# A two-layer attention and FFN kernel: layer 1's products and the scaling of its quantised weights move from setup into attention 0's steps, and loads are issued in order of first use

## Chip, cores and metric

One core of one Trainium2 chip runs the program. The metric is device time in microseconds (us) of one execution; the profile's span, from the first to the last instruction, is a little shorter than that.

## What is computed

The input x is 8 batches of 512 rows of 256 columns, with a context of 64 rows per batch. There are two layers, each an attention over the context and a feed-forward net (FFN):

```
x = x + attention0(layernorm(x), ctx)     # softmax attention, output product Wo
x = x + ffn0(layernorm(x))                # shared GEGLU expert + 1 of 8 experts per row
x = x + attention1(layernorm(x), ctx)     # softmax attention, no output product
x = x + ffn1(layernorm(x))                # quantised: w_gate, w_up, w_down to integers

attention:  softmax((x Wq + bq)(ctx Wk + bk)^T / 16) (ctx Wv + bv)
quantised w:  s = max|w| per row / 127;  q = clip(round(w / s), -128, 127)
```

What depends on the weights and the context alone is made once. For an attention these are the key products folded into the query weights (`score_w`, `score_b`: a row of x times `score_w` gives its scores) and the values (`value_o`; in layer 0 with Wo folded in). For ffn1 these are the integer weights, transposed, in bf16 (`gateT`, `upT`, `downT`), and their scales.

## The kernel before

The program is written by hand, engine by engine: one block each for SyncE (L334, DMA issues), GpSimd (L422), TensorE (L603), ScalarE (L943) and VectorE (L1174). Each engine runs its block in order, and semaphores tie the blocks together. Nothing is planned by a scheduler: the order of the lines is the order of each engine's work. `end_phase` (L125) makes every engine wait for all others; setup, attention 0, the shared expert, the routed experts and so on are such phases. 5 names matter in what follows: P = 128 partitions, KC = 2 chunks of 128 columns, TB = 4 row tiles per batch, B = 8 batches, M2 = 6 chunks of ffn1's 704 inner columns.

**Setup** (until `setup_done`) does the following.
- SyncE issues the loads in this order (L336 to L352): the context, seven 256x256 weights, five bias columns and five other small ones, w_gate, w_up, w_down, and last all of x (4 MB) in one transfer. Then it zeroes a DRAM buffer (L356) and places the values (L362): four DMAs, two per layer, that put the odd and the even batches into `value_o`.
- GpSimd makes constants, then loads the three pieces (1 MB each) of the shared expert's weights through its own queue (L451) and splits each into a high and a low part (L459, L461; 128x2048 elements each). The split is `split_piece`. At the end comes the first rstd, the inverse square root of batch 0's variance (L475).
- TensorE waits for all seven weights, transposes the context and four weights (L642, L646), makes keys and values of both layers (L612, the helper `product`), the score weights of both layers, and the values of both layers. Between these it transposes the integer weights (`turn_quantised`, L626 and L633). At the end it spreads w_down's scales over a row (L678).
- ScalarE copies results out of PSUM (L958 to L977), among them the transposed integer weights (`copy_quantised`, L949 and L953), and loads a function table for one sigmoid (L975).
- VectorE scales the quantised weights (`quantise_weights`, L1226; per tensor: maximum L1238, scale L1239, inverse L1240, multiplication L1241, clip L1242, rounding L1244, one part for five chunks and one for the last 64 rows), takes the first batch's layernorm (`first_stats`, `first_rows`; L1186, L1193, L1199), and adds the value biases (L1264).

**Attention 0** is a loop in steps s = -1 to 8, the same on every engine (`skewed`, L105): each step works on batch f = s+1 up to its softmax, on b = s from its probabilities to the sum with x, and on h = s-1 from its second layernorm to the router's logits. TensorE's order in a step is: transpose the probabilities of b (L701), transpose the normalised rows of f (L711), half of b's output (L612), scores of f (L735, L740), transpose the second normalised rows of h (L748), the other half of b's output, the logits of h (L612). VectorE's order is: statistics of f+1, second normalisation of h (L1199), sum of b's first half (L1278), the maximum and difference of f's scores (L1295, L1298), normalisation of f+1, the softmax's rest (L1312 to L1316), sum of b's second half, statistics of b (L1186 to L1193). GpSimd does only the rstd of each statistics (L475). ScalarE copies between, and its logits copy (L1044) ends a step. SyncE stores the transposed rows of h (L370).

A step's first wait in step 0 shows the manner of the code:

```
                if n == 0 and isinstance(s, int) and s == 0:
                    pe.wait_ge(sem("values_placed"), 16 * 4)
                stages = [(turn_probs, b), (turn_rows, f)]
```

Of the kernel before, what the change touches and what calls it, by code (L numbers as in the profile page):

```python
# [26 lines left out]
ds = bass.ds  # L27
# [29 lines left out]
def build(nc, x, ctx_tokens, Wq0, bq0, Wk0, bk0, Wv0, bv0, Wo0, bo0, w1s, w2s, w3s, W1, W2, W3, Wg,  # L57
# [105 lines left out]
    gate_s = keep("gate_s", [P, M2], F32)  # L163
    up_s = keep("up_s", [P, M2], F32)
# [46 lines left out]
    here = region(half_ring, stage_at)  # L211
    value_pair = [here(f"value_pair{n}", [P, B // 2, C], F32) for n in range(2)]
    ctxT = here("ctxT", [P, KC, B * KV], F32)
    raw = {n: here(f"raw_{n}", [P, KC, C], F32) for n in ("q0", "k0", "v0", "o0", "q1", "k1", "v1")}
    turned = {n: here(f"turned_{n}", [P, KC, C], F32) for n in ("k0", "v0", "q1")}
    keyT = [here(f"keyT{n}", [P, KC, B * KV], F32) for n in range(2)]
    valT0 = here("valT0", [P, KC, B * KV], F32)
    bias_col = here("bias_col", [P, 5, KC], F32)
    zeros = here("zeros", [P, C], F32)
    ctx_sb = value_pair[0]  # L220
    bo_row = here("bo_row", [P, C], F32)
    bv_row = here("bv_row", [P, C], F32)
    diag = turned["k0"][:, :, 0:P]
    here = region(arena_at, limit)
    raw_gate = here("raw_gate", [P, M2, C], F32)
    raw_up = here("raw_up", [P, M2, C], F32)
    raw_down = here("raw_down", [P, KC, I2], F32)
    q_bf = here("q_bf", [P, M2 * C], BF16)
    w_inv = here("w_inv", [P, 3, M2], F32)
# [12 lines left out]
    here = region(arena_at, arena_at + 16 * 1024)  # L242
    xn2T = here("xn2T", [P, KC, SEQ], F32)
    xn3 = xn2
    here = region(arena_at + 16 * 1024, limit)
    logits = here("logits", [P, TILES, E], F32)


    here = region(stage_at + 3072, arena_at)
# [69 lines left out]
    small = (("q0", Wq0), ("k0", Wk0), ("v0", Wv0), ("o0", Wo0), ("q1", Wq1), ("k1", Wk1), ("v1", Wv1))  # L319
# [15 lines left out]
    def _(sp):  # L335
        sp.dma_start(ctx_sb[:, :, :], chunks(ctx_tokens)).then_inc(sem("ctx_loaded"), 16)  # L336
        for name, w in small:
            sp.dma_start(raw[name][:, :, :], chunks(w)).then_inc(sem("weights_loaded"), 16)
        with nc.allow_non_contiguous_dma(reason="bias columns, a few bytes"):
            for n, b in enumerate(biases):  # L340
                sp.dma_start(bias_col[:, n, :], b.rearrange("(k p) -> p k", p=P)).then_inc(sem("small_loaded"), 16)
            sp.dma_start(Wg_sb[:, :, :], chunks(Wg)).then_inc(sem("small_loaded"), 16)
            sp.dma_start(bo_row[:, :], bo0.partition_broadcast(P)).then_inc(sem("small_loaded"), 16)
            sp.dma_start(bv_row[:, :], bv1.partition_broadcast(P)).then_inc(sem("small_loaded"), 16)
            sp.dma_start(clips[:, 0:1], clip_x.partition_broadcast(P)).then_inc(sem("small_loaded"), 16)
            sp.dma_start(clips[:, 1:2], clip_down.partition_broadcast(P)).then_inc(sem("small_loaded"), 16)
        whole = (M2 - 1) * P
        for dst, w in ((raw_gate, w_gate), (raw_up, w_up)):
            sp.dma_start(dst[:, 0:M2 - 1, :], chunks(w[0:whole, :])).then_inc(sem("quant_loaded"), 16)
            sp.dma_start(dst[0:LAST2, M2 - 1, :], w[whole:I2, :]).then_inc(sem("quant_loaded"), 16)  # L350
# [3 lines left out]
        sp.wait_ge(sem("zeros_made"), 1)  # L354
        sp.wait_ge(sem("piece_loaded0"), 16 * 2)
        sp.dma_start(rows_dram.rearrange("(b p) c -> p b c", p=P),  # L356
                     zeros[:, :].unsqueeze(1).to_broadcast([P, SORTED, C])).then_inc(sem("rows_zeroed"), 16)

        for n in range(2):
            sp.wait_ge(sem("values_dve"), n + 1)  # L360
            for odd in range(2):
                sp.dma_start(value_o[n][:, :, :].rearrange("k (p o) c -> k p o c", o=2)[:, :, odd, :],  # L362
                             value_pair[n][odd * KV:(odd + 1) * KV, :, :]).then_inc(sem("values_placed"), 16)
        sp.wait_ge(sem("rows_zeroed"), 16)
        end_phase(sp, "setup_done")

# [5 lines left out]
        sp.wait_ge(sem("rows_stored"), 16 * B)  # L372
        end_phase(sp, "attend0_done")
# [49 lines left out]
    def _(pool):  # L423
# [6 lines left out]
        pool.memset(zeros[:, :], 0.0).then_inc(sem("zeros_made"), 1)  # L430
# [38 lines left out]
        split_piece(0, 2, 0, 32, 3)  # L469
        pool.wait_ge(sem("piece_split"), 3)  # L470
# [133 lines left out]
    def _(pe):  # L604
# [10 lines left out]
        def turn_quantised(n):  # L615

            pe.wait_ge(sem("w_quant"), n + 1)
            if n > 0:
                pe.wait_ge(sem("w_copied"), n)
            if n < 2:  # L620
                q = q_bf[:, :].rearrange("p (m c) -> p m c", m=M2)
                for k in range(KC):
                    bank = ps[:, 6 + k, :].bitcast(BF16)
# [3 lines left out]
            else:  # L627
                q = q_bf[:, 0:KC * I2].rearrange("p (k i) -> p k i", k=KC)
# [22 lines left out]
        for n, w in enumerate((turned["k0"], raw["k1"], turned["v0"])):  # L651
            for m in range(KC):
                ins = product(ps[:, 2 * n + m, :], [(w[:, k, m * P:(m + 1) * P], ctxT[:, k, :]) for k in range(KC)])
# [926 lines left out]
```

## Time and profile before

| | us |
|---|---|
| runs of the kernel before | 1099.01, 1105.03, 1115.78; median 1105.03 |
| the profiled execution, its own time | 1100.61 |
| its span | 1098.6 |
| setup, until TensorE's first transposes of attention 0 | 73.59 |
| attention 0, until SyncE's first issue behind it | 73.59 to 205.36 |
| TensorE busy over the span | 976.2 (89%) |
| VectorE, ScalarE, GpSimd busy over the span | 542.4, 388.2, 429.6 |

All durations of the trace come from that one execution, and starts are counted from the start of its span. In the rows PE is TensorE, PEld its weight loads, DVE is VectorE, ACT is ScalarE, POOL is GpSimd and SP is SyncE. A q behind an engine's name (SPq, POOLq) is its queue of DMA issues. PEclk is the clock that TensorE was granted, as a share of 2.4 GHz: 0.50 is 1.2 GHz. A group x4 of the timeline lasts from its first start to its last end.

### The profile page before, as it was taken

Reading aid. Unit: us, or ns where it says so; the run is one execution under the profiler, and the core shown is the slowest. Engines: PE = TensorE matmul, PEld = TensorE weight load, DVE = VectorE, ACT = ScalarE, POOL = GpSimd, SP = SyncE. Lnnn points to the kernel's source line nnn. Section 1 sums busy time; section 2 is a strip of 40 time slices with the busy share of each in tenths; the row PEclk is TensorE's granted clock in tenths of the full one; section 3 lists DMA queues with packets and bytes.
Section 4 is the critical chain, followed back from the end, with each engine's and each line's share of the span. In section 5 each row is a group of like instructions: output and inputs, shape, how many; then the busy total and the mean of one; then the engine's idle time right before and its main releaser. Section 6 shows DMA issues by size and latency. Waiting matters only on the chain.

```text
span 1098.6 us, 17715 instructions
## 1 busy us (share of the span) xinstructions
PE 976.2 (89%) x5419; PEld 776.7 (71%) x5433; DVE 542.4 (49%) x1037; ACT 388.2 (35%) x648; POOL 429.6 (39%) x248
## 2 busy tenths in 40 slices
PE   3679999599999997999999999999989879877764
PEld 2256776488788886888888888888878756632233
DVE  0856773273663343333332333333326559838987
ACT  1132222232232332233233233233223246757585
POOL 6501110037730004472388944765048242115312
PEclk9788998699999998999999999999999979969999
DMA  8910000113320001222043232231022011100018
GB/s 272 356 39 20 39 38 39 58 48 116 143 95 19 0 19 52 102 67 100 29 143 120 90 138 106 67 109 58 24 74 71 20 39 58 58 1 0 1 23 130
DMA packets 49327, 81.88 MB, mean 75 GB/s; under 512 B 5520, under 2 KB 37264, under 8 KB 49296
## 3 DMA queue, kind: packets, MB, share of 16 engines
q0 software_dynamic: 14928, 43.52, 12.8%
q1 hardware_dynamic: 34368, 37.97, 10.6%
q8 instruction: 17, 0.28, 0.1%
q14 instruction: 14, 0.11, 0.0%
HBM read 53.95 MB, written 26.48 MB: 73 GB/s over the span
## 4 chain that ended last, share of the span: by engine, by line
PE 72%; DVE 12%; issue 6%; ACT 5%; SPq 2%; DMA 1%; DVEq 1%; POOL 0%; POOLq 0%; ACTq 0%
PE ps L828 20%; PE ps L789 15%; PE ps L855 10%; PE ps L612 9%; PE ps L800 6%; PE ps L836 3%; PE ps L740 2%; PE ps L608 2%; DVE stats L1186 1%; PE ps L711 1%; DVE s_lo L1414 1%; DMA raw_down<-in_L_ffn_w_down_dram 1%; PE ps L843 1%; ACT sx_hi L1059 1%; ACT h_all L1153 1%
## 5 line engine op out<-in xcount | busy, mean ns | idle before, releaser
L459 POOL TENSOR_TENSOR ring<-stage,ones_f 128x2048 fp32r<-128x2048 f32 x30 | 109.9, 3665 | 234.2 <-DVEq L127 112.8
L828 PE MATMUL ps<-ring,x_hi 128*128 x624 | 177.4, 406 | 2.3 <-DVE x_lo L1438 2.3
L789 PE MATMUL ps<-sx_hi,ring 128*128 128x512 f32 x512 | 170.6, 399 | 8.3 <-DVE sx_lo L1402 6.1
L461 POOL TENSOR_TENSOR ring<-stage,ring 128x2048 fp32r<-128x2048 f32 x30 | 139.3, 4643 | 2.4
L1428 DVE TENSOR_TENSOR hid<-ps,gelu 128x512 f32<-128x512 f32 x78 | 53.9, 691 | 161.2 <-ACT gelu L1079 161.2
L828 PEld LDWEIGHTS ps<-ring,x_hi 128*128 128x128 f32 x624 | 112.5, 190 | 23.1 <-issue 2.9
L789 PEld LDWEIGHTS ps<-sx_hi,ring 128*128 128x128 f32 x512 | 97.4, 190 | 29.8 <-issue 6.1
L475 POOL TENSOR_TENSOR rstd<-var_eps,neg_half 128x4 f32<-128x4 f32 x32 | 33.5, 1046 | 216.7 <-DVE var_eps L1193 214.3
L855 PE MATMUL ps<-ring,hT_hi 128*128 x624 | 116.7, 287 | 1.2 <-DVE hT_lo L1432 1.2
L1079 ACT ACTIVATE gelu<-ps 128x512 f32<-128x512 f32 x78 | 46.7, 599 | 172.1 <-PE ps L828 172.1
L789 PE MATMUL ps<-sx_lo,ring 128*128 128x512 f32 x256 | 101.6, 397 | 0.0
L1432 DVE TENSOR_TENSOR hT_lo<-ps,hT_hi 128x512 fp32r<-128x512 f32 x78 | 53.4, 686 | 94.8 <-ACT hT_hi L1084 94.8
L800 PE MATMUL ps<-ring,s_hi 128*128 128x256 f32 x512 | 95.4, 285 | 2.8 <-DVE s_lo L1414 2.1
L855 PEld LDWEIGHTS ps<-ring,hT_hi 128*128 128x128 f32 x624 | 96.6, 191 | 1.5 <-issue 1.4
L828 PE MATMUL ps<-ring,x_lo 128*128 x312 | 97.3, 393 | 0.0
L800 PEld LDWEIGHTS ps<-ring,s_hi 128*128 128x128 f32 x512 | 82.4, 191 | 9.8 <-DVE s_lo L1414 5.9
L1414 DVE TENSOR_TENSOR s_lo<-s_hid,s_hi 128x512 fp32r<-128x512 f32 x64 | 69.0, 1079 | 39.9 <-ACT s_hi L1071 39.9
L1410 DVE TENSOR_TENSOR s_hid<-ps,s_hid 128x512 f32<-128x512 f32 x64 | 44.1, 689 | 89.8 <-PE ps L789 89.7
L855 PE MATMUL ps<-ring,hT_lo 128*128 x312 | 88.1, 282 | 0.0
L1071 ACT CAST s_hi<-s_hid 128x512 fp32r<-128x512 f32 x64 | 39.6, 619 | 111.5 <-DVE s_hid L1410 111.5
L800 PE MATMUL ps<-ring,s_lo 128*128 128x256 f32 x256 | 72.4, 283 | 0.0
L828 PEld LDWEIGHTS ps<-ring,x_lo 128*128 128x128 f32 x312 | 59.0, 189 | 13.8
(247 smaller groups left out, 1646.9 us busy)
## 6 DMA issues: line engine op xcount, KB each, us to landing
stage<-in_L_ffn_W_dram POOLq DMA_DIRECT2D x24, 1024.0 KB, 6.1
rows_dram<-zeros SPq DMA_DIRECT2D x1, 4992.0 KB, 23.2
xb<-rows_dram SPq DMA_DIRECT2D x39, 128.0 KB, 2.0
y_dram<-y_sb SPq DMA_DIRECT2D x39, 128.0 KB, 1.7
x_sb<-in_x_dram SPq DMA_DIRECT2D x1, 4096.0 KB, 23.2
rowsT_dram<-xn2T SPq DMA_DIRECT2D x8, 512.0 KB, 2.6
sx<-rowsT_dram SPq DMA_DIRECT2D x8, 512.0 KB, 3.2
out_dram<-x_sb SPq DMA_DIRECT2D x7, 512.0 KB, 3.0
```

The lines of the kernel that those rows point to most:

```text
L459: pool.tensor_tensor(out=hi, in0=stage[:, n, :], in1=ones_f[:, 0:1].to_broadcast([P, PIECE]), op=ALU.mult).then_inc(sem("hi_split"), 1)
L461: pool.tensor_tensor(out=lo, in0=stage[:, n, :], in1=hi.bitcast(F32), op=ALU.subtract).then_inc(sem("piece_split"), 1)
L612: ins = pe.matmul(dst, lhsT, rhs, start=(n == 0), stop=(n == len(pairs) - 1))
L789: ins = pe.matmul(ps[:, 2 * q + m % 2, :], shared_piece(buf, q, part, k, m * P, P), xs[:, k, :], start=(k == 0 and part == 0 and xs is sx_ ...
L800: ins = pe.matmul(ps[:, 4 + j // 2, (j % 2) * C:(j % 2 + 1) * C], hs[m % 4][:, j * P:(j + 1) * P], shared_piece(buf, 2, part, m, 0, C), st ...
L828: ins = pe.matmul(ps[:, 2 * half + u, :], xs[:, k, :], ring_flat[:, ds(w + at, HALF)], start=(k == 0 and xs is x_hi and part == 0), stop=( ...
L855: ins = pe.matmul(ps[:, 7, 0:C], hs[half][:, m, :], ring_flat[:, ds(w + at, C)], start=(half == 0 and m == 0 and hs is hT_hi and part == 0 ...
L1079: act.activation(gelu[half][:, :], ps[:, 2 * half, :], ACT.Gelu).then_inc(sem(f"gelu{half}"), 1)
L1410: dve.tensor_tensor(out=here, in0=ps[:, 2 + m % 2, :], in1=here, op=ALU.mult).then_inc(sem("s_hid"), 1)
L1414: dve.tensor_tensor(out=s_lo[m % 4][:, :], in0=here, in1=s_hi[m % 4][:, :].bitcast(F32), op=ALU.subtract).then_inc(sem("s_lo"), 1)
L1428: dve.tensor_tensor(out=hid[half][:, :], in0=ps[:, 2 * half + 1, :], in1=gelu[half][:, :], op=ALU.mult).then_inc(sem(f"hid{half}"), 1)
L1432: dve.tensor_tensor(out=hT_lo[half][:, :, :].rearrange("p m t -> p (m t)"), in0=ps[:, 4 + half, :], in1=hT_hi[half][:, :, :].rearrange("p ...
```

## The change

Setup keeps only what layer 0's attention needs. The rest moves into attention 0's steps, and loads are issued in order of first use:
- SyncE loads the context, the layer 0 weights k and v (TensorE's first wait is for these three), o and q, then batch 0 of x, the layer 1 weights, batch 1, the other six batches, and at the end w_gate, w_up and w_down. The ten small loads go to ScalarE's queue. Zeroing the DRAM buffer and placing layer 1's values follow `setup_done`.
- GpSimd splits the third piece in step -1, behind the rstd of batch 1, instead of in setup; the zeros are made behind it.
- TensorE makes layer 1's keys and values in step -1, its score weights in step 0. It transposes the integer weights of w_gate at the start of step 7, of w_up at the start of step 8, of w_down behind the last step, together with the scale row. ScalarE's copies of these and the sigmoid follow them.
- VectorE scales the quantised weights in pieces behind its own part of a step: half of w_down behind step 0 and step 7, one chunk of w_gate and w_up together behind each of steps 1 to 6. A piece now has a semaphore between its operations in place of `link`, and rounds into buffers of its own.
- The tiles are laid out anew, so that none of the moved work writes what attention 0 uses.

The core of the diff (allocations and unchanged products left out):

```
     def _(sp):
         sp.dma_start(ctx_sb[:, :, :], chunks(ctx_tokens)).then_inc(sem("ctx_loaded"), 16)
-        for name, w in small:
-            sp.dma_start(raw[name][:, :, :], chunks(w)).then_inc(sem("weights_loaded"), 16)
...
+        load_weights("ctx_loaded", (("k0", Wk0), ("v0", Wv0)))
+        load_weights("weights_loaded", (("o0", Wo0), ("q0", Wq0)))
+        load_x("x_loaded0", 0, 1)
+        load_weights("late_loaded", (("k1", Wk1), ("v1", Wv1), ("q1", Wq1)))
+        load_x("x_loaded1", 1, 2)
+        load_x("x_loaded2", 2, B)
...
-        sp.dma_start(x_sb[:, :, :], chunks(x)).then_inc(sem("x_loaded"), 16)
...
+        place_values(0)
         end_phase(sp, "setup_done")
+        place_values(1)
+        sp.wait_ge(sem("zeros_made"), 1)
+        sp.dma_start(rows_dram.rearrange("(b p) c -> p b c", p=P),
+                     zeros[:, :].unsqueeze(1).to_broadcast([P, SORTED, C])).then_inc(sem("rows_zeroed"), 16)
...
         split_piece(0, 1, 1, 16, 2)
-        split_piece(0, 2, 0, 32, 3)
-        pool.wait_ge(sem("piece_split"), 3)
...
             if has(s + 2):
                 rstd_of("ln0", 0, s + 2)
+            if isinstance(s, int) and s == -1:
+                split_piece(0, 2, 0, 32, 3)
+                pool.wait_ge(sem("piece_split"), 3)
+                pool.memset(zeros[:, :], 0.0).then_inc(sem("zeros_made"), 1)
...
         def turn_quantised(n):
-            pe.wait_ge(sem("w_quant"), n + 1)
+            pe.wait_ge(sem("inner_quant"), M2)
+            if n == 2:
+                pe.wait_ge(sem("down_quant"), KC)
+            pe.wait_ge(sem("at_xT"), B)
...
+        turn_weights("k0", 2)
+        turn_weights("v0", 3).then_inc(sem("turned_ps"), 1)
+        pe.wait_ge(sem("weights_loaded"), 16 * 2)
+        turn_weights("o0", 4).then_inc(sem("turned_ps"), 1)
         pe.wait_ge(sem("turned_act"), 1)
+        by_ctx(turned["k0"], ctxT, 6)
         pe.wait_ge(sem("turned_dve"), 1)
+        by_ctx(turned["v0"], ctxT, 0).then_inc(sem("keys_ps"), 1)
         pe.wait_ge(sem("keys_act"), 1)
+        by_ctx(raw["q0"], keyT[0], 2)
+        pe.wait_ge(sem("small_loaded"), 16 * N_SMALL)
+        bias_scores(0, 5)
+        pe.wait_ge(sem("keys_act"), 2)
+        pe.wait_ge(sem("turned_dve"), 2)
+        values_of(0, 6)
         end_phase(pe, "setup_done")
...
-                if n == 0 and isinstance(s, int) and s == 0:
-                    pe.wait_ge(sem("values_placed"), 16 * 4)
+                first, second = (n == 0 and isinstance(s, int) and s == at for at in (-1, 0))
+                if second:
+                    pe.wait_ge(sem("values_placed0"), 32)
+                    pe.wait_ge(sem("values_dve"), 2)
+                if n == 0 and isinstance(s, int) and s >= B - 1:
+                    turn_quantised(s - B + 1)
+                if second:
+                    pe.wait_ge(sem("turned_dve"), 3)
...
+                if first:
+                    pe.wait_ge(sem("late_loaded"), 16 * 3)
+                    turn_weights("q1", 3).then_inc(sem("turned_ps"), 1)
...
+                if first:
+                    by_ctx(raw["k1"], ctxT, 6).then_inc(sem("keys_ps"), 1)
+                    values_of(1, 4)
+                if second:
+                    pe.wait_ge(sem("keys_act"), 3)
+                    by_ctx(turned["q1"], keyT[1], 6).then_inc(sem("scores_ps"), 1)
...
+                if second:
+                    pe.wait_ge(sem("scores_act"), 2)
+                    bias_scores(1, 6)
...
         attend(0)
+        turn_quantised(2)
+        pe.wait_ge(sem("down_diag"), 1)
+        for k in range(KC):
+            ins = pe.matmul(ps[:, 2, k * P:(k + 1) * P], ones_f[:, :], diag[:, k, :], start=True, stop=True)
+        ins.then_inc(sem("down_row_ps"), 1)
         end_phase(pe, "attend0_done")
...
         attend(0)
+        copy_quantised(2)
+        act.wait_ge(sem("down_row_ps"), 1)
+        act.copy(down_row[:, :], ps[:, 2, 0:C])
+        act.activation(clip_sig[:, :], clips[:, :], ACT.Sigmoid)
         end_phase(act, "attend0_done")
...
+        def quantise(w, s, inv, q, rows, k, width, name, at):
+            def then(ins, n):
+                ins.then_inc(sem(name), 1)
+                at_least(dve, name, at + n)
+            top = w_top[0:rows, 0:k]
+            then(dve.tensor_reduce(top, w, X, ALU.max, apply_absolute_value=True), 1)
+            then(dve.tensor_scalar(top, top, 1.0 / QMAX, None, ALU.mult), 2)
+            dve.tensor_copy(s, top)
+            then(dve.reciprocal(inv, top), 3)
+            then(dve.tensor_tensor(out=w, in0=w, in1=inv.unsqueeze(2).to_broadcast([rows, k, width]), op=ALU.mult), 4)
+            then(dve.tensor_scalar(w, w, QMAX, QMIN, ALU.min, ALU.max), 5)
+            return dve.tensor_scalar(q, w, MAGIC, -MAGIC, ALU.add, ALU.add)
...
+            def step_and_weights(s, odd):
+                step(s, odd)
+                if n == 0 and isinstance(s, int) and s == -1:
+                    keep_values(1, 4, bv_row)
+                if n == 0 and isinstance(s, int) and s == 1:
+                    dve.wait_ge(sem("quant_loaded"), 16 * 5)
+                    dve.wait_ge(sem("piece_split"), 3)
+                if n == 0 and (not isinstance(s, int) or 1 <= s <= M2):
+                    quantise_inner(s - 1)
+                if n == 0 and isinstance(s, int) and s in (0, 7):
+                    k = (0, 7).index(s)
+                    if k == 0:
+                        dve.wait_ge(sem("quant_loaded"), 16 * 5)
+                    quantise_down(k)
+                if n == 0 and isinstance(s, int) and s == 7:
+                    dve.wait_ge(sem("down_quant"), KC)
+                    for k in range(KC):
+                        ins = dve.tensor_scalar(diag[:, k, :], ident[:, :], down_s[:, k:k + 1], None, ALU.mult)
+                    ins.then_inc(sem("down_diag"), 1)
```

## Rows read from the trace of the kernel before

**Rows 1.** Windows of setup and attention 0: length, busy time per engine, clock, DMA.
```profile
0.00:73.59 73.59, 41.58 (x144) 23.56 (x145) 38.81 (x54) 14.09 (x26) 32.02 (x28) 0.87 0.75 242
73.59:205.36 131.77, 119.54 (x624) 88.90 (x624) 74.11 (x251) 33.82 (x49) 16.23 (x15) 0.86 0.10 36
```

**Rows 2.** Chain that ended last, in time: start us, us, what it was.
```profile
17.98 8.94 DMA raw_down<-in_L_ffn_w_down_dram
...
73.59 1.97 PE ps L711 x8
```

**Rows 3.** DMA issues at 2.0 to 2.5 and 3.92 us: KB, us to landing.
```profile
raw_k<-in_L_xattn_Wk_dram SPq DMA_DIRECT2D x1, 256.0 KB, 4.7
...
stage<-in_L_ffn_w1s_dram POOLq DMA_DIRECT2D x1, 1024.0 KB, 9.6
```

**Rows 4.** Timeline of setup, GpSimd, VectorE, SyncE: start, us, operation, idle before.
```profile
13.62 3.59 POOL L459 TENSOR_TENSOR ring<-stage,ones_f 128x2048 fp32r<-128x2048 f32 x1 [8.06 <-DMA stage<-in_L_ffn_w1s_dram]
...
27.01 4.51 POOL L461 TENSOR_TENSOR ring<-stage,ring 128x2048 fp32r<-128x2048 f32 x1
...
69.53 1.21 DVE L1264 TENSOR_TENSOR value_pair<-ps,bv_row 128x1024 f32<-128x1024 f32 x1
69.64 3.47 SPq L362 DMA_DIRECT2D value_o<-value_pair  x4
```

**Rows 5.** Timeline of setup, TensorE and ScalarE.
```profile
15.66 1.94 PE L642 MATMUL ps<-ident,value_pair 128*128 128x128 f32 x8 [15.66 <-DMA raw_v<-in_L_xattn_Wv_dram]
...
22.79 5.37 PE L612 MATMUL ps<-ctxT,turned_k 128*128 128x512 f32 x8 [2.07 <-DVE turned_q L1222]
...
28.00 3.60 PE L612 MATMUL ps<-ctxT,raw_k 128*128 128x512 f32 x8
...
44.51 1.69 PE L626 MATMUL ps<-ident_bf,q_bf 128*128 128x128 bf16 x12 [9.49 <-DVEq L1245]
...
69.22 1.71 ACT L953 COPY downT<-ps 128x256 bf16<-128x256 bf16 x6 [7.18 <-PE ps L633]
...
70.95 1.28 ACT L975 ACT_TABLE_LOAD   x1
```

**Rows 6.** VectorE groups by form: busy us, mean ns; last, one line's min/median/max ns.
```profile
L1199 DVE TENSOR_SCALAR xn<-x_sb,mv,rstd 128x256 f32<-128x256 f32 x32 | 11.0, 407 | 3.7 <-POOL rstd L475 3.7
...
L1242 DVE TENSOR_SCALAR raw_gate<-raw_gate 128x1280 f32<-128x1280 f32 x1 | 4.1, 4108 | 0.0
...
L1238 DVE TENSOR_REDUCE gate_s<-raw_gate 128x5 f32<-128x1280 f32 x1 | 1.5, 1487 | 4.3 <-DMA raw_down<-in_L_ffn_w_down_dram 4.3
L1238 DVE TENSOR_REDUCE up_s<-raw_up 128x5 f32<-128x1280 f32 x1 | 1.5, 1487 | 1.8 <-PE ps L626 1.8
...
L1242 DVE TENSOR_SCALAR raw_up<-raw_up 128x1280 f32<-128x1280 f32 x1 | 0.8, 826 | 0.0
...
L1414 DVE TENSOR_TENSOR s_lo<-s_hid,s_hi x64: 683/693/4321, 217.4 to 872.2; 128x512 fp32r<-128x512 f32 x64
```

**Rows 7.** Windows: step -1, start of step 0, one middle step, step 7.
```profile
73.59:83.75 10.16, 6.80 (x26) 5.59 (x27) 5.15 (x19) 2.71 (x3) 1.01 (x1) 0.50 0.28 50
83.75:88.30 4.55, 4.55 (x17) 3.61 (x18) 1.72 (x9) 1.59 (x2) 1.01 (x1) 0.50 0.00 0
124.05:137.84 13.79, 13.22 (x79) 9.92 (x80) 9.64 (x34) 4.04 (x6) 2.29 (x2) 1.00 0.09 39
179.11:190.95 11.84, 11.12 (x30) 6.75 (x30) 2.58 (x10) 2.54 (x3) 1.01 (x1) 0.57 0.05 20
```

**Rows 8.** Timeline of steps 7 and 8.
```profile
179.11 0.60 PE L701 MATMUL ps<-ident,shifted 128*64 128x128 f32 x4 [0.48 <-ACT logits L1044]
...
179.49 0.17 DVE L1193 TENSOR_SCALAR var_eps<-mv 128x4 f32<-128x4 f32 x1
...
196.98 1.38 DVE L1199 TENSOR_SCALAR xn<-x_sb,mv,rstd 128x256 f32<-128x256 f32 x4 [1.22 <-POOL rstd L475]
...
205.11 0.19 ACT L1044 COPY logits<-ps 128x32 f32<-128x32 f32 x1 [2.73 <-PE ps L612]
```

More of the change, by code:

```diff
@@ L335, in _, with load_weights @@
     def _(sp):
-        sp.dma_start(ctx_sb[:, :, :], chunks(ctx_tokens)).then_inc(sem("ctx_loaded"), 16)
-        for name, w in small:
-            sp.dma_start(raw[name][:, :, :], chunks(w)).then_inc(sem("weights_loaded"), 16)
[L339 to L346, printed above, removed]
+        def load_weights(name, pairs):
+            for dst, w in pairs:
+                sp.dma_start(raw[dst][:, :, :], chunks(w)).then_inc(sem(name), 16)
@@ L952, in copy_quantised, with add_bias, keep_scores @@
                     rows = P if m < M2 - 1 else LAST2
-                    ins = act.copy(downT[0:rows, m, :], ps[:, 6 + m // 4, :].bitcast(BF16)[0:rows, (m % 4) * C:(m % 4 + 1) * C])
+                    ins = act.copy(downT[0:rows, m, :], ps[:, m // 4, :].bitcast(BF16)[0:rows, (m % 4) * C:(m % 4 + 1) * C])
             ins.then_inc(sem("w_copied"), 1)
+        with nc.allow_non_contiguous_dma(reason="bias columns, a few bytes"):
+            for n, b in enumerate(biases):
+                act.dma_start(bias_col[:, n, :], b.rearrange("(k p) -> p k", p=P)).then_inc(sem("small_loaded"), 16)
+            act.dma_start(Wg_sb[:, :, :], chunks(Wg)).then_inc(sem("small_loaded"), 16)
+            act.dma_start(bo_row[:, :], bo0.partition_broadcast(P)).then_inc(sem("small_loaded"), 16)
+            act.dma_start(bv_row[:, :], bv1.partition_broadcast(P)).then_inc(sem("small_loaded"), 16)
+            act.dma_start(clips[:, 0:1], clip_x.partition_broadcast(P)).then_inc(sem("small_loaded"), 16)
+            act.dma_start(clips[:, 1:2], clip_down.partition_broadcast(P)).then_inc(sem("small_loaded"), 16)
+        def add_bias(dst, bank, b):
+            for m in range(KC):
+                ins = act.activation(dst[:, m, :], ps[:, (bank + m) % 8, :], ACT.Identity, bias=bias_col[:, b, m:m + 1])
+            ins.then_inc(sem("keys_act"), 1)
+        def keep_scores(n, bank):
+            for m in range(KC):
+                ins = act.copy(score_w[n][:, m, :], ps[:, bank + m, :])
+            return ins
         act.wait_ge(sem("turned_ps"), 1)
@@ L1203, in first_stats @@
         def first_stats(n, i):
+            if n == 0 and isinstance(i, int) and i < 3:
+                dve.wait_ge(sem(f"x_loaded{i}"), 16)
             if n == 1:
@@ new lines, in quantise_inner, with quantise_down @@
+        def quantise_inner(m):
+            rows = LAST2 if isinstance(m, int) and m == M2 - 1 else P
+            at = ds(m, 1)
+            flat = lambda t: t[0:rows, :, at, :].rearrange("p n m c -> p (n m) c")
+            quantise(flat(raw_inner), inner_s[0:rows, :, at].rearrange("p n m -> p (n m)"), inner_inv[0:rows, :], flat(q_inner),
+                     rows, 2, C, "inner_step", 5 * m).then_inc(sem("inner_quant"), 1)
+        def quantise_down(k):
+            quantise(raw_down[:, k:k + 1, :], down_s[:, k:k + 1], down_inv[:, :], q_down[:, k:k + 1, :], P, 1, I2,
+                     "down_step", 5 * k).then_inc(sem("down_quant"), 1)
```

224 lines of the change are left out of this document (97 added, 127 removed).

## Prediction

> **What bounds the kernel now.** I read the busy time by stage first, then the chain of waits through setup, then single instructions in order of time, and last what steps 6 to 8 of attention 0 wait for. The stages show two bounds [rows 1]. In setup (0 to 73.59 us) TensorE is busy 41.6 us and VectorE 38.8 us; neither is full, so a chain through both sets the end. In attention 0 (to 205.36 us) TensorE is busy 119.5 of 131.8 us: that stage is TensorE's. The chain [rows 2] names what starts and ends setup's part of it: the load of w_down, on whose semaphore the whole scaling of the quantised weights waits, and attention 0's first transposes at 73.59. The change takes work out of a stage bound by a chain and puts it into a stage bound by TensorE. So the question is how much of it stays visible there.
>
> **What setup loses.** TensorE waits for three loads and not for eight. The third load of the queue, issued at about 2.0, landed after 4.7 us [rows 3], so at 6.7 instead of 15.66 [rows 5]. TensorE's own chain from there: 20 transposes at 1.94/8 = 0.24 us are 4.9; two hand-overs to the copying engines at 2.07 (the idle before the first product) are 4.1; eight products of 512 columns are 5.4 while the clock rises; four more and two bias rows are 2.7 at the full clock's 3.60/8 = 0.45 and 5.4 at half of it; eight of 256 columns are 1.8 to 3.6 [rows 5]. It ends at 25.6 to 29.1.
>
> GpSimd ends later, and I take it for the new bound. It splits two pieces of the shared expert ahead of its first rstd. The first begins when its 1 MB lands, 9.6 us after its issue [rows 3], at 13.62; the second ends at 27.01 + 4.51 = 31.5 [rows 4]. The third split leaves setup. The small loads now go through a third queue beside these. At the rate of that 1 MB their 0.27 MB would cost it up to 2.6 us, at best nothing; I add 0.5, near the lower end, as they are issued ahead of it. Behind 32.0 follow: rstd until VectorE goes on, 1.2; four normalisations, 1.4 [rows 8]; the values' addition, 1.2; two of the four placing DMAs at 3.47/4, 1.7; and 0.5 from the last issue's end (69.64 + 3.47 = 73.11) to TensorE's start [rows 2, 4]. Setup ends at 38.0 and not at 73.6: **35.6 us less**. The x loads are no obstacle: the first batch is the queue's sixth transfer, 0.5 MB behind 1.5 MB, and GpSimd asks for its statistics only at 32.
>
> **What attention 0 gains, step by step.**
> (a) Step -1. It lasts 10.16 us, of which TensorE works 6.80; for the rest it waits for the softmax [rows 7]. Added are four transposes of q1 (1.0), four products of 512 columns and eight of 256, together as eight full ones: 3.6 to 7.2. TensorE then ends at 11.4 to 15.0, and step 0 also waits for the second values' addition (1.2): 12.6 to 16.2, so 2.4 to 6.0 later. Against it stands the clock: the first 4.55 us of step 0 ran at 0.50 [rows 7]; if the fuller step raises the clock, 2.3 us come back. Bounds 0.1 and 6.0, **taken 3.3**. GpSimd's third split also lies here: 3.59 + 4.51 = 8.1 us, begun after the rstd of batch 1, by estimate 3.4 us into the step (2.1 for the statistics, 1.2 for the rstd [rows 8]), and ended at 11.5. A VectorE operation with both operands in SBUF can be held by a split (median 0.69, worst 4.32 us [rows 6]); the softmax's last multiplication is such a one, and would end at about 12. That is inside the range.
> (b) Step 0: four products and two bias rows, 2.7 at the full clock, 5.4 at half. **Taken 2.7**: nothing on TensorE covers them.
> (c) VectorE scales half of w_down behind step 0. Scaled by 704/1280 from the reduction (1487 ns, and as much for the multiplication) and the clip (826 ns, and as much for the rounding) [rows 6], with three small ones at 0.17 [rows 8] and the waits: 3.5 us. The transposes of the normalised rows in step 1 stand behind it. VectorE idles 13.79 - 9.64 = 4.15 us in a later step [rows 7], but step 0 has no router products that lengthen it. Bounds 0 and 3.5, **taken 2.0**.
> (d) Steps 2 to 6: a piece of 2 x 256 columns costs 2 x 0.64 + 2 x 0.40 + 3 x 0.17, with waits 2.9 us. The 4.15 us of idle hold it, though not all of them lie ahead of those transposes: 0 to 0.4 a step. **Taken 1.0 in all**, up to 2. If that cover were gone, each step would cost 2.9.
> (e) Step 7: TensorE now starts by waiting for the sixth piece. VectorE's statistics end at 179.66, the piece at 182.6; TensorE began at 179.11 [rows 8]: 3.5 us, and 1.69 for twelve bf16 transposes [rows 5], 5.1 in all. Queued behind the wait are the transposes of the probabilities, and ScalarE's copies behind them. But this step ran at 0.57 for 11.84 us [rows 7], and an earlier rise of the clock could give 3.7 back. Bounds 1.4 and 5.1, **taken 3.5**.
> (f) Step 8: the other half of w_down and the diagonal, 3.5 + 0.5, come ahead of the last normalisation, which waited 1.22 us for GpSimd [rows 8]: **2.8**. TensorE's second group of transposes is hidden there.
> (g) The tail. Before, ScalarE's copy of the logits (0.19, from 205.11 [rows 8]) ended the stage. Now come twelve transposes (1.69), six copies (1.71), one of the row (0.3), a table load (1.28) and the sigmoid (0.2) [rows 5], without cover: **5.0**. In setup the same table load was on no path, as the stage waited for the placing DMAs.
> The rows' zeroing moves into step -1 and has the stage to land in. No later stage changes.
>
> Sum: 3.3 + 2.7 + 2.0 + 1.0 + 3.5 + 2.8 + 5.0 = 20.3 us given back; all low ends make 12.0, all high ends 29.8. Net 35.6 - 20.3 = **15.3 us less**. The profiled execution took 1100.61 us, so 1085.3. The median of the runs shown, 1105.03, lies 4.4 higher; I go half of that way: **1087**.
>
> One rule of the Trainium skill speaks against term (a). The rows: a clip of 1280 columns took 4108 ns beside a split (gate) and 826 without (up), while the reduction took 1487 in both places [rows 6]. Less the 0.17 us of the smallest operations, the clip runs at 0.51 ns a column and the reduction at 1.03; the normalisation, 407 ns for 256 columns, runs at 0.93, like the kind that was not held. The Trainium skill, "SBUF — State Buffer", "Who interferes with whom", says that a tensor_scalar can take the port pair that VectorE shares with GpSimd, and that whoever starts first holds it for its whole instruction. The normalisation is a tensor_scalar; by that rule it would wait out the split.
>
> **Rivals.**
> R1, the moved work is hidden and the clock stays up: all low ends, 35.6 - 12.0 = 23.6 less, 1077. For it: VectorE's idle 4.15 us a step. Against it: the tail and step 0, which have no cover. Chance 0.17.
> R2, GpSimd's split holds the whole of step -1: the four normalisations begin at 11.5, then 1.4 for them, 1.1 for the softmax's last three operations (two like the normalisation, one small) and 1.2 for the values' addition, so step 0 starts at 15.2, 5.0 later, and the clock falls in the wait. Term (a) is 5.0 instead of 3.3: 1087.0 on the profiled scale, 1089 as forecast is counted. The rates above speak against it. Chance 0.10. This is what the Trainium skill's rule above would do.
> R3, slower: VectorE becomes the bound of attention 0. The place is the scaling behind each of steps 0 to 7. The price is 2.9 us a piece by my count, and the idle 4.15 us take it; what is beyond them counts eight times. 15.3/8 = 1.9, so from 6.1 us a piece on the change loses, and at 8 us it ends near 1085 + 8 x 3.85 = 1116. For it: the same scaling's clip took 4108 ns when held [rows 6]. Against it: no split runs after step -1. Chance 0.04.
> R4, setup hardly shrinks, as something else ends as late: the small loads on ScalarE's queue are the candidate, since the first key copy waits for all ten. At 20 they cost nothing. If they land at 40, a hand-over (2.1), six products (2.7), the values (1.8), their addition (1.2), the placing (1.7) and the end (0.5) follow: setup ends at 50, 23.6 less, and the sum is 3.3 less, 1097. For it: nothing shows ScalarE's queue loading beside two others. Against it: they are few bytes. Chance 0.06.
>
> **Chances.** The forecast has 0.63, R1 0.17, R2 0.10, R4 0.06, R3 0.04. About 2% (22 us) is what a measurement of this kernel can tell from no change. Faster by more than that needs R1 or nearly all of it, or a lucky median: 0.20. Slower by more needs R3 beyond its point: 0.03. The rest, 0.77, is within 2%. The range takes in R1, R2, R4 and all high ends with the queue's 2.1 (1097): 1076 to 1099.
>
> **What would show it.** Right: attention 0's first transposes at 36 to 40 us, with VectorE's first normalisation released by GpSimd; step 0 some 3 us late; steps 2 to 5 still 13.8 to 14.2 us apart; TensorE idle some 3.5 us ahead of step 7 until VectorE's scaling; some 5 us of ScalarE behind the last logits; attention 0 about 152 us long. Wrong: setup's end above 45, steps 2 to 5 above 15 us, or setup plus attention 0 shorter by more than 22 us.

## The result, and the profile after

The changed kernel takes **1099.18 us** (median of 20 runs, 1089.78 to 1109.85), the kernel before 1103.66 beside it (20 runs). The ratio is 0.9946, 95% interval 0.992 to 0.9972: 0.5% faster, where 1087 us, 1.5%, were forecast. The ratios leave disturbed runs out; the medians here are over all runs.

The runs of one kernel differ by about 2%, so two profiles of the changed kernel stand here: the first (1104.64 us, span 1103.0) and that of the first experiment, the same code again (1096.20 us, span 1094.6). Windows of the first, with the columns of [rows 1]: setup; attention 0; step 0; step 3; from the start of step 6 to the shared expert's first product.

```profile
0.00:36.80 36.80, 20.30 (x65) 11.43 (x66) 8.90 (x17) 6.79 (x11) 21.81 (x25) 0.97 0.99 314
36.80:206.97 170.17, 154.34 (x704) 110.21 (x704) 99.24 (x311) 41.68 (x66) 24.64 (x18) 0.77 0.19 65
54.69:72.12 17.43, 17.43 (x67) 9.57 (x67) 7.13 (x23) 3.08 (x5) 1.01 (x1) 0.90 0.94 302
108.11:121.89 13.78, 13.22 (x78) 9.92 (x79) 11.99 (x41) 4.04 (x6) 2.29 (x2) 1.00 0.10 39
151.43:212.75 61.32, 44.55 (x194) 32.60 (x195) 22.83 (x68) 17.37 (x28) 4.31 (x12) 0.61 0.09 35
```

Setup is 36.8 us shorter [rows 1], where 35.6 were forecast. Attention 0 gives 38.4 us back in this profile, not 20.3. The middle step says where not to look: 13.78 us with TensorE at 13.22, as before [rows 7], although VectorE now works 11.99 us in it and not 9.64. Two other stretches hold the loss. From the start of step 6 to the shared expert the kernel before took 45.74 us:

```profile
165.41:211.15 45.74, 33.90 (x155) 24.81 (x155) 14.44 (x45) 11.23 (x15) 4.32 (x12) 0.70 0.12 47
```

Here it is 61.32, and the granted clock (the value behind the five busy times) fell from 0.70 to 0.61. By stretch, from TensorE's starts in the traces:

| stretch, us | before | forecast | first profile | second profile |
|---|---|---|---|---|
| setup | 73.59 | -35.6 | 36.80 (-36.8) | 36.46 (-37.1) |
| steps -1 and 0 | 22.97 | +6.0 | 35.32 (+12.4) | 33.10 (+10.1) |
| steps 1 to 5 | 68.85 | +3.0 | 79.31 (+10.5) | 71.65 (+2.8) |
| step 6 to the shared expert | 45.74 | +11.3 | 61.32 (+15.6) | 64.02 (+18.3) |

Of the +10.5 in the first profile 7.6 are a stretch at the lower clock in step 2 (86 to 102 us; the step took 21.37 us and VectorE's work in it 12.03, as in step 3), which the second profile does not have, and 1.6 another in step 5. Step -1 on TensorE, VectorE and GpSimd, first profile (start, us, operation, idle before):

```profile
44.17 5.70 PE L624 MATMUL ps<-ctxT,raw_k 128*128 128x512 f32 x8
49.71 3.62 PE L624 MATMUL ps<-raw_v,ctxT 128*128 128x256 f32 x16
54.69 0.60 PE L715 MATMUL ps<-ident,shifted 128*64 128x128 f32 x4 [1.36 <-issue]
...
45.81 3.55 DVE L1264 TENSOR_SCALAR xn<-x_sb,mv,rstd 128x256 f32<-128x256 f32 x4
...
43.67 4.51 POOL L471 TENSOR_TENSOR ring<-stage,ring 128x2048 fp32r<-128x2048 f32 x1
```

Read the counts against the code. Layer 1's keys are four products (two halves of the output, two of the contraction), and the row counts eight; the values are eight, and the row counts sixteen. **In this trace each fp32 product is two records**, while a transpose is one (the eight of a batch's rows count eight). Lines 3 to 5 are for the experiments: VectorE's normalisation, 1.4 us elsewhere, took 3.55 and ended at 49.4, behind GpSimd's split, which ended at 48.2; TensorE worked on its own values until 53.3 and began step 0 at 54.7.

The waits ahead of steps 7 and 8 in the second profile:

```profile
164.58 1.69 PE L641 MATMUL ps<-ident_bf,q_inner 128*128 128x128 bf16 x12 [3.74 <-DVE q_inner L1307]
...
187.70 1.97 PE L779 MATMUL ps<-ident,xn 128*128 128x128 f32 x8 [5.23 <-DVE xn L1264]
...
205.23 0.76 PE L828 MATMUL ps<-sx_hi,ring 128*128 128x512 f32 x1 [8.30 <-DVE sx_lo L1489]
```

### The profile page after: what moved, and what is told of

It reads as the page before. It is cut to its first block, busy times and chain, and to the rows that moved or that the text cites. A ratio compares the mean times of both kernels' runs of the same rounds, so it can differ in the third digit from the quotient of the medians.

```text
span 1103.0 us, 17776 instructions
## 1 busy us (share of the span) xinstructions
PE 997.0 (90%) x5419; PEld 791.7 (72%) x5433; DVE 531.6 (48%) x1060; ACT 389.1 (35%) x650; POOL 428.6 (39%) x248
## 3 DMA queue, kind: packets, MB, share of 16 engines
q1 hardware_dynamic: 32192, 37.69, 10.5%
## 4 chain that ended last, share of the span: by engine, by line
PE 76%; DVE 10%; ACT 5%; issue 4%; POOL 2%; DMA 2%; DVEq 1%; POOLq 0%; ACTq 0%; SPq 0%
PE ps L867 20%; PE ps L828 15%; PE ps L624 11%; PE ps L894 10%; PE ps L839 6%; PE ps L875 3%; PE ps L763 3%; PE ps L620 2%; PE ps L725 2%; DVE stats L1251 1%; PE ps L779 1%; DMA stage<-in_L_ffn_w1s_dram 1%; DVE s_lo L1501 1%; PE ps L758 1%; PE ps L882 1%
## 5 line engine op out<-in xcount | busy, mean ns | idle before, releaser
L1501 DVE TENSOR_TENSOR s_lo<-s_hid,s_hi 128x512 fp32r<-128x512 f32 x64 | 66.0, 1032 | 39.8 <-ACT s_hi L1136 39.8
```

Of the source, the lines that this page charges most:

```text
L1501: dve.tensor_tensor(out=s_lo[m % 4][:, :], in0=here, in1=s_hi[m % 4][:, :].bitcast(F32), op=ALU.subtract).then_inc(sem("s_lo"), 1)
```

## The experiments

Three theories. **T1:** layer 1's products are twice as long as counted and lie bare on TensorE. **T2:** the late scaling on VectorE makes TensorE wait, and the clock falls with it. **T3** (the prediction's R2): GpSimd's split sets step -1. The kernel before had a median of 1104.92 us beside e1 to e4, 1104.13 beside e6 to e11, 1102.49 beside e12 to e14, 1099.72 beside e15 to e17 and 1105.19 beside e18 to e20, so small differences between these groups mean nothing.

### The changed kernel again: e1_again, e18_after_third

No edit.

> The changed kernel once more. If layer 1's products are what fills the start of attention 0, steps -1, 0 and 1 have the lengths of the first profile (17.9, 17.4 and 14.6 us, each within 1.5 where the granted clock is the same). If the stretches at the lower clock in steps 2 and 5 to 8 (7.6 + 1.6 + 6.1 + 3.7 us above their lengths before) belong to the run and not to the steps, some of them stand elsewhere or not at all here, and the steps at the full clock are 13.8 us; if a cause inside the steps (VectorE's scaling) makes them, they stand in the same steps again. Time 1095 to 1104 us either way.

> The changed kernel as it is, beside the next two on the same chip: 1096 to 1100 us, mean clock 0.937 to 0.942.

1098.92 us (ratio 0.9888, 0.9837 to 0.9939) and 1101.40 us (0.9974, 0.9936 to 1.0012). e18 lies above what was expected of it, with a clock of 0.9345 (median). Steps -1 and 0 each keep their lengths within 1.7 us. Of the lower clock, the stretch in step 2 goes (3 us in e18), but both have one of 13 to 16 us within step 6, where the first profile has 3. From step 7 on the clock is low in all three. So the end of attention 0 repeats, the steps ahead of it do not. e18, from step 6 to the shared expert:

```profile
145.64:210.50 64.86, 45.97 (x195) 33.75 (x195) 22.62 (x67) 17.49 (x28) 4.31 (x12) 0.61 0.08 33
```

### Fewer columns: e2_few_columns

```diff
-                    by_ctx(raw["k1"], ctxT, 6).then_inc(sem("keys_ps"), 1)
+                    by_ctx(raw["k1"], ctxT, 6, 16).then_inc(sem("keys_ps"), 1)
...
-                    by_ctx(turned["q1"], keyT[1], 6).then_inc(sem("scores_ps"), 1)
+                    by_ctx(turned["q1"], keyT[1], 6, 16).then_inc(sem("scores_ps"), 1)
```

Values and bias row likewise; one more set of transposes in setup, where TensorE waits, fills a bank.

> Layer 1's key, score, bias and value products do 16 of their columns; each step of the setup and of attention 0 keeps its instructions and waits. If these products are the missing term, step -1 falls from 17.9 to about 11 us and step 0 from 17.4 to about 12 us, attention 0 is about 12 us shorter and the median about 1087 us. If GpSimd's third split in step -1, which holds the normalisation of batch 1 for 3.5 us, sets the end of that step, step -1 stays above 14 us and the whole gains 7 us at most. If the lower clock is the whole of what was missed, steps -1 and 0 each lose 2 us or less.

1100.34 us (0.9978, 0.9936 to 1.002): nothing gained, and the experiment is a poor one. Its rows:

```profile
44.47 1.83 PE L624 MATMUL ps<-ctxT,raw_k 128*128 128x16 f32 x8
46.14 3.57 PE L624 MATMUL ps<-raw_v,ctxT 128*128 128x16 f32 x16
51.93 1.03 PE L718 MATMUL ps<-ident,shifted 128*64 128x128 f32 x4 [2.21 <-DVE value_pair L1295]
```

A product of 16 columns still took 223 ns a record at the half clock, so the values cost 3.57 us, as with 256 columns at the full one. Step -1 lasted 14.82 us, the answer expected of the split: TensorE now waited 2.21 us behind VectorE, whose normalisation took 3.58. And TensorE stayed at the half clock to 54 us and again from 62 to 72. Its runs have a granted clock of 0.930 (median), the changed kernel's 0.938. What left TensorE came back as clock. It does not decide T1.

### Step -1: e6_split_later, e9_keys_setup, e12_all_split_later

```diff
 # e6, and in e12, e15, e20
-            if isinstance(s, int) and s == -1:
+            if isinstance(s, int) and s == 0:
                 split_piece(0, 2, 0, 32, 3)
 # e9: TensorE, end of setup; and in e11 to e13, e15, e20
         values_of(0, 6)
+        pe.wait_ge(sem("late_loaded"), 16 * 3)
+        turn_weights("q1", 0).then_inc(sem("turned_ps"), 1)
+        pe.wait_ge(sem("scores_act"), 1)
+        by_ctx(raw["k1"], ctxT, 4).then_inc(sem("keys_ps"), 1)
```

> GpSimd's third split goes from step -1 into step 0. If the split's hold of VectorE's port sets the end of step -1, the normalisation of batch 1 takes 1.4 us in place of 3.5 us and step -1 falls from 17.4 to about 15 us. If TensorE's products (key and value products of layer 1, 5.2 and 3.6 us) set it, the normalisation is shorter but step -1 stays within 0.5 us of 17.4, and the time is the changed kernel's, 1097 to 1100 us.

> The transposes of layer 1's query weights and layer 1's key products go back into the setup, behind layer 0's values, where TensorE waits 6 us for GpSimd and the placing; the value and score products stay in steps -1 and 0. If uncovered product time on TensorE is the missing term, the setup still ends at 36.5 to 38.5 us, step -1 falls from 17.4 to 11 to 12.5 us, and at an equal clock the kernel is 4 to 6 us faster than the changed one: median about 1094 us. If GpSimd's hold sets step -1 it stays above 14.5 us. If the clock eats whatever is saved, the step is shorter and the median is still 1097 to 1100 us.

> The version with all moves (keys in the setup, last scaling in step 7, transposes late, sigmoid early) with GpSimd's third split in step 0 in place of step -1. With the key products gone from step -1, the split's hold of the normalisation (5.6 us in place of 1.4 us) should be what ends that step: without it step -1 falls from 14.4 to 10.5 to 12 us and step 0 grows by 1 us at most; median 1082 to 1084 us. If TensorE's work sets the end of step -1 after all, the step stays at 14 us and the time at 1085 us.

1099.97 us (0.9968, 0.993 to 1.0005), 1095.87 (0.9928, 0.9896 to 0.996) and 1083.83 (0.9815, 0.9756 to 0.9874). Step -1 lasted 14.02, 14.62 and 12.14 us. e6, where the clock rose at 41 us and not at 48:

```profile
42.40 3.65 PE L624 MATMUL ps<-ctxT,raw_k 128*128 128x512 f32 x8
45.89 3.62 PE L624 MATMUL ps<-raw_v,ctxT 128*128 128x256 f32 x16
```

At the full clock keys and values are 7.3 us, and with the split gone the normalisation is 1.37. The step still ends with TensorE's values and their addition; its 3.3 us (I expected the old length) are the clock. e16, further down, shows the other side: it has the split in step -1 and the changed kernel's code up to step 7, but there the clock rose at 39 us. Step -1 took 14.81 us, the normalisation 5.75, and TensorE waited for VectorE:

```profile
51.55 0.60 PE L720 MATMUL ps<-ident,shifted 128*64 128x128 f32 x4 [2.48 <-DVE value_pair L1304]
```

So in the changed kernel T1 holds. T3 sets nothing where the clock rises late, and some 0.8 us (14.81 against 14.02) where it rises early. In e9 the keys are gone from the step, and now T3 does:

```profile
43.86 5.63 DVE L1264 TENSOR_SCALAR xn<-x_sb,mv,rstd 128x256 f32<-128x256 f32 x4
...
51.72 0.60 PE L719 MATMUL ps<-ident,shifted 128*64 128x128 f32 x4 [3.76 <-DVE value_pair L1292]
```

The normalisation waits out the split, and TensorE waits 3.76 us behind it. e12 takes the split away too: 1.37 us again, and the step is the shortest of all. The prediction argued from rates that this normalisation would not be held. It is held, 5.63 us against 1.37, and one of its four operations alone took 4.60. The Trainium skill, "SBUF — State Buffer", "Who interferes with whom", calls the shared port pair an exclusive lock, and here the trace agrees.

### The scaling: e3_no_scaling, e4_turns_late, e14_down_step7, e10_scaling_step7

```diff
 # e3: VectorE's seven operations become two
+            dve.tensor_scalar(s, w[:, :, 0], 0.0, 0.01, ALU.mult, ALU.add)
+            return dve.tensor_scalar(q, w, 100.0, 1.0, ALU.mult, ALU.mult)
 # e4: these two lines go from the start of a step to its end; ScalarE's copies likewise
                 if n == 0 and isinstance(s, int) and s >= B - 1:
                     turn_quantised(s - B + 1)
 # e10, on e4: behind step 7's normalisation (e14: without the first call)
+                if n == 0 and isinstance(s, int) and s == B - 1:
+                    quantise_inner(M2 - 1)
+                    quantise_down(1)
...
```

> VectorE's scaling of the quantised weights is cut from seven instructions (2.8 us for 512 columns) to two (0.6 us); maxima, reciprocals and clipping are left out. If this work on VectorE is what lengthens steps 2 to 6 and lets the clock fall, all of these steps go back to 13.8 us at the full clock and attention 0 is 10 to 15 us shorter, median near 1086 us. If layer 1's products and the run's own clock are the causes, only the wait of 3.7 us for the last piece ahead of step 7 goes: attention 0 is 3 to 5 us shorter, median 1094 to 1097 us, and lower-clock stretches remain somewhere.

> The transposes of the scaled gate and up weights stand at the end of steps 7 and 8 in place of their starts (and the second set in banks 4 and 5), so that TensorE no longer waits for the sixth scaled piece. If that wait costs what the profile shows, the 3.7 us go, nothing over 1 us stands in their place, and attention 0 is 3 to 4 us shorter net of about 1 us of copies that now lie at its end: median 1095 to 1096 us, or 1091 if TensorE also keeps the full clock through steps 7 and 8. If the tail's copies are the bound, the time is merely moved to the tail: the same within 1 us.

> Of the last scaling only the second half of the down weights moves into step 7; the sixth piece of gate and up stays behind step 6; the transposes are late. If the 3.4 us behind step 7 are what delays the rows of step 8, TensorE's wait there is 3 us or less in place of 4.3 to 5.2 us, and at an equal clock the kernel gains 1.5 to 3 us on late transposes alone; median 1094 us. If the sixth piece behind step 6 is the dearer one, the median stays at 1096 to 1098 us against 1086 us with both moved.

> The sixth scaled piece and the second half of the down weights go from behind steps 6 and 7 into step 7, where VectorE has no softmax to do and waits; the transposes of the scaled weights stand at the ends of steps 7 and 8. If late scaling on VectorE is what TensorE waits for, both waits go (3.7 us ahead of step 7, and 3 to 5 us for the rows in step 8 become at most 3.5 us as before), attention 0 is 5 to 7 us shorter at an equal clock, median 1091 to 1094 us. If VectorE's load in the middle steps lets the clock fall, steps 2 to 5 still show stretches at the lower clock and the median stays within 3 us of the changed kernel's.

| kernel | median, us | ratio (interval) | clock, median of runs |
|---|---|---|---|
| e3, little scaling | 1092.49 | 0.988 (0.9811 to 0.995) | 0.943 |
| e4, transposes late | 1096.99 | 0.9877 (0.9829 to 0.9924) | 0.942 |
| e14, and half of w_down in step 7 | 1094.01 | 0.991 (0.9868 to 0.9953) | 0.9425 |
| e10, and the sixth piece in step 7 | 1086.25 | 0.9849 (0.9811 to 0.9886) | 0.949 |

e4 removes the 3.74 us wait; its median lies 1.9 us under e1's, which the intervals (0.9877 and 0.9888) do not tell apart. e14 shortens step 8's wait from e4's 4.33 to 2.75 us. e10 was to be 1091 at best; it is 1086, and its last steps show why:

```profile
156.58 2.03 PE L624 MATMUL ps<-WoT,xnT 128*128 128x256 f32 x4 [0.71 <-issue]
174.57 1.97 PE L780 MATMUL ps<-ident,xn 128*128 128x128 f32 x8 [2.74 <-DVE xn L1267]
```

There is no wait ahead of step 7, and its profile has the full clock from 82 to 156 us, as the kernel before has from 89 to 180. e3, which leaves out most of the scaling, lies between the two answers expected of it.

T2's wait is right: e4, e14 and e10 are without it. Its clock half holds for one fall alone. In the three profiles of the changed kernel TensorE's wait ahead of step 7 begins at 165.9, 160.8 and 166.3 us, and the granted clock falls within it, near 168, 163 and 168. In e10's profile it falls near 157 us, when step 7 has begun (155.27), as in the kernel before (near 181, step 7 from 179.11). The stretch in step 6 is another matter. In the second profile it lasts from 142 to 157 us and is over before the wait begins. e17's profile of the kernel before has one in step 6 too (170 to 182 us), and e12's and e20's have one in a middle step though their last scaling lies in step 7. So the wait does not bring it, and no run here shows what does.

### Idle products: e11_all, e13_all_fillers, e15_all_split_fillers, e16_after_fillers, e17_before_fillers, e19_after_fillers_step7, e20_best

e11 joins e9 and e10 and sets the sigmoid in setup. The others let TensorE work for nothing where it waits:

```diff
+        def fill(bank, count):
+            pe.wait_ge(sem("down_quant"), 1)
+            for _ in range(count):
+                pe.matmul(ps[:, bank, :], ones_bf[:, :], q_down[:, 0, 0:SEQ], start=True, stop=True)
 # behind step 7's first transposes, behind step 7, in step 8, behind attention 0
+                    fill(2, 3)
...
+                    fill(2, 12)
...
+                    fill(2, 5)
...
+        fill(7, 24)
```

> Both of the moves above, and the sigmoid with its table load in the setup in place of the end of attention 0. If the terms are separate they add: 5 + 6 + 1.5 us, median 1084 to 1088 us. If the clock gives back what the waits gave, 1092 to 1098 us with a lower mean clock than the changed kernel's.

> The version with all moves, with 44 idle products (bf16, 512 columns, into a free bank) where TensorE waits: 3 behind step 7's first transposes, 12 behind step 7, 5 behind step 8's transposes, 24 after the end of attention 0. If TensorE's pauses in steps 7 and 8 are what keeps it at the lower clock from 154 to 163 and from 171 to 194 us, the second stretch ends at 180 us or does not begin, and the median falls by 4 to 7 us to 1078 to 1081 us. If the clock there does not follow the pauses, the stretches stay and the time is 1085 to 1088 us.

> All moves, the third split in step 0, and the 44 idle products. If the two gains are separate (1.2 us from the split, 5.2 us from the idle products over the version with all moves at 1085.0), the median is 1077 to 1080 us; if the clock falls elsewhere in turn, 1081 us or more.

> The changed kernel with the same 44 idle products in steps 7 and 8 and behind attention 0. If the lower clock there is a loss that the change brought, it gains 5 us or more (median 1094 us or less) and the kernel before gains 2 us or less from the same products. If the loss stood in both, both gain the same 4 to 6 us.

> The kernel before with the same 44 idle products at the same places. If the lower clock from 195 to 214 us cost it as much as the changed kernel, its median falls by 4 to 6 us to 1098 to 1100 us. If the loss in the changed kernel was new, it falls by 2 us at most.

> The changed kernel with idle products where TensorE waits: 10 in the 3.7 us ahead of step 7, 3 and 12 in and behind step 7, 5 in step 8, 8 behind attention 0. If the lower clock of steps 7 and 8 is 7 us or more of the miss, the median is 7 us or more under the changed kernel's on this chip (1087 to 1091 us) at a mean clock of 0.95 or more. If it is worth less than 3 us, the median is 1095 us or more.

> All moves, the third split in step 0, and idle products with 12 in place of 24 behind attention 0: 1076 to 1080 us if the last 12 only held up the shared expert, 1081 us or more if they kept the clock.

| kernel | median, us | ratio (interval) | clock, median of runs |
|---|---|---|---|
| e11, all moves | 1085.03 | 0.9855 (0.9804 to 0.9906) | 0.9465 |
| e13, e11 and idle products | 1079.85 | 0.9784 (0.9723 to 0.9845) | 0.9585 |
| e15, e12 and idle products | 1081.48 | 0.9803 (0.975 to 0.9855) | 0.9555 |
| e16, changed kernel, idle products | 1087.28 | 0.9879 (0.982 to 0.9939) | 0.957 |
| e17, kernel before, idle products | 1102.95 | 0.998 (0.9942 to 1.0018) | 0.9505 |
| e19, as e16, 10 more ahead of step 7, 8 at the end | 1092.60 | 0.9854 (0.9795 to 0.9913) | 0.950 |
| e20, as e15, 12 at the end | 1074.68 | 0.9748 (0.9687 to 0.9808) | 0.9595 |

By the medians e19 lies 8.8 us under e18, on the same chip. The profile to lay beside e19's is the first of the changed kernel: both have the lower clock in the same places of steps 2 and 5, and their step 6 begins at 151.33 and 151.43. From there e19 takes 55.63 us and not 61.32:

```profile
151.33:206.96 55.63, 46.32 (x230) 31.58 (x233) 22.84 (x68) 17.37 (x28) 4.31 (x12) 0.79 0.10 39
```

TensorE is busier (46.32), at a clock of 0.79 and not 0.61. With ten idle products in the wait ahead of step 7 the clock stays full until 171 us; without them it falls near 168. (e18's own stretch is 64.86, but 7.4 of it are the lower clock in its step 6, and its profiled execution was only 3.8 us longer than e19's, 1101.54 against 1097.77.)

e16's median is 12 to 14 us under the three of the changed kernel, none of which stands beside it. The kernel before gains nothing that the interval shows (0.998, 0.9942 to 1.0018): its clock rises to 0.9505, but the last 24 products take 7.04 us where TensorE had waited 6.08, and hold up the shared expert. So the changed kernel wins back time at the end of attention 0 that the kernel before, by this test, does not. How much of it is the change's own loss stays open, as those 24 products may hide a gain. e15 lies 1.5 us above its forecast; its interval is too wide to say whether the split's and the idle products' gains add. e20, below its forecast, is the fastest version, 2.5% (1.9 to 3.1) under the kernel before; in its profile the last stretch takes 47.26 us, all moved work included:

```profile
141.08:188.34 47.26, 43.04 (x223) 28.23 (x226) 22.89 (x68) 15.90 (x26) 4.31 (x12) 0.86 0.12 45
```

## Why the prediction was wrong

**The setup was right**: 36.80, 36.46 and 36.99 us (e18) against 38.0, with the normalisation released by GpSimd's rstd:

```profile
32.43 1.38 DVE L1264 TENSOR_SCALAR xn<-x_sb,mv,rstd 128x256 f32<-128x256 f32 x4 [10.72 <-POOL rstd L483]
...
36.80 1.97 PE L725 MATMUL ps<-ident,xn 128*128 128x128 f32 x8 [6.49 <-SPq L127]
```

TensorE's own part of that sum was short and was covered: rows of four products were read as eight there too, and TensorE ended at 30.3 us, not at 25.6 to 29.1.

**Terms (a) and (b) were mis-sized.** The step that failed is "four products of 512 columns and eight of 256, together as eight full ones: 3.6 to 7.2". The row of 3.60 us was read as eight products, and it is four. The four keys alone are 3.65 at the full clock and the eight values 3.62: 7.3, with 8.8 to 9.2 as the clock was. Likewise (b): 3.65 + 1.88 = 5.5 and not 2.7. (a) and (b) together were 6.0; measured 10.1 to 12.6 in the three profiles. Step -1 alone grew by 7.2 to 7.9, above its high end of 6.0; step 0 grew by only 2.9 to 4.6, as its clock rose from 0.81 to 0.90 or 1.00. A count of the loop in the code would have shown it. The Trainium skill, "FP8 and Floating Point Precision", "TensorE Precision Notes", gives true FP32 four passes through the array. By 3.65/4 us a product of 512 columns takes 1.78 ns a column, 4.3 cycles of 2.4 GHz, and the trace agrees.

**Terms (c) and (d) were right** where the clock was full: step 1 grew by 0.8 to 0.9 us (taken 2.0), steps 2 to 5 by 0 or 0.4 each.

**Term (e) had the right wait and the wrong sign for the clock.** The wait was 3.74 us (3.5 forecast) and the transposes 1.69. But 3.5 was taken for both, as "an earlier rise of the clock could give 3.7 back". Nothing came back. From step 7 to the shared expert the clock was 0.50 in the first profile and 0.59 in the other two, against 0.58 before. And step 6, at the full clock before, lost 1.2, 6.3 and 7.4 us to a lower one (in the second profile 21.25 us busy, less 13.22 and 1.69). The first line is the kernel before from step 7 on, the other two are step 6 of the second profile and the rest behind it:

```profile
179.11:211.15 32.04, 20.68 (x77) 14.88 (x77) 7.83 (x25) 7.19 (x9) 3.31 (x11) 0.58 0.13 50
...
141.21:166.20 24.99, 21.25 (x90) 15.42 (x90) 13.41 (x43) 4.15 (x6) 2.01 (x2) 0.66 0.05 22
166.20:205.23 39.03, 23.70 (x105) 17.34 (x105) 9.44 (x25) 13.34 (x22) 2.29 (x10) 0.59 0.11 41
```

The loss in step 6 is not in the prediction, and no run ties it to the change.

**(f) and (g) were right**: step 8 has 1.8 us more of wait and 1.1 of transposes (2.8 forecast), and from the last router product to the shared expert 10.9 us against 6.1 (5.0 forecast).

The two causes can be weighed. Over all 257 runs with a recorded clock, fitted with a level for each kernel and one slope, 0.01 of granted clock is worth 9.1 us (scatter 2.0). At a clock of 0.94 the changed kernel (44 runs) is 9.9 us faster than the one before (98 runs), where 15.3 were forecast: the 5.4 that lack are about what (a) and (b) were short of. Its mean clock is 0.938 and the other's 0.9436, which is 5.1 us. That leaves some 5 us, as measured. The fit is arithmetic on run times; e16 and e19 are the experiments behind its second half, and how it divides between the new wait and the stretches in middle steps is open.

**The rivals.** R2's hold was real, but hidden behind the longer products where the clock rose late, and worth 0.8 us where it rose early. R1 did not occur: step -1 alone took more than its high end. R3 did not occur: pieces of 2.8 us fit. R4 did not occur. What stays open is what starts a stretch at the lower clock in a middle step: the profile of e17 has three, at 108, 125 and 170 us, in steps that its edit does not touch, so they come without the change too.

## What to carry to other kernels

Count the instructions in the code before a row's count is divided by: records and operations need not be one to one, and a bare term is then wrong by a factor. Work that moves out of a stage in which TensorE waits into one that it fills costs its full length, so look first for the wait that is left in the old stage (here 6 us behind the setup, which hold the keys). And a new wait on TensorE is to be priced with the clock that it can lose (here the fall near 168 us), not alone by its length; late work on another engine belongs where that engine has a gap, as in step 7.

## What was not expected of the hardware

The run times of the kernel before stand in groups, near 1099, 1105 and 1112 us, with granted clocks of about 0.948, 0.943 and 0.936. A stretch of 13 us at the half clock costs the 6.3 us seen in step 6, which is also about the distance of the groups. That the two belong together is argued from the sizes, not shown. At the full clock an fp32 record of 256 columns took 226 ns (3.62 us for 16) and one of 16 columns about 128 (1.02 us for eight, in step 0 of e2): a sixteenth of the columns still cost more than half. At the half clock 16 columns took 223 ns.
